# Feeding the first count-matrix sweep of a graph network from the end of the stage before, and a reciprocal put behind the splits of sweep 4

### What is the reference?

```python
x = ln(x + gated(x))     # weighted segment sums of both directions, a projection of 6 x 128 rows, sigmoid/tanh gate
x = ln(x + sage(x))      # 3 times: relu(mean over in-edges(x[src] + e_msg) @ Wl.T + bl + x @ Wr.T)
x = ln(x + gcn(x))       # 2 times: sum over in-edges, scaled by dinv = rsqrt(degree + 1) on both ends
x = ln(x + gcn_bn(x))    # once more, with a batch norm and relu
```

### Which lines change?

Three edits.

1. **Pieces.** SP issues the 10 DMAs of sweep 1's range 0 right after the last degree store, ahead of the epilogue's ranges 2 to 6; sweep 1's own place for them is empty. (The other branch waits for them first.)
2. **Halves.** `scale` and `unscale` of sweep 1 are set before the epilogue (`first_scale`). Piece j needs the tiles up to 5j+4, whose last one lies in `PIECE_RANGE[j]` = 1, 2, 3, 4, 6. Its halves are made in the epilogue's loop two ranges later, behind the gates, the root, the moments and the normalisation of that turn (turns 3, 4, 5, 6), and the last behind the loop. At sweep 1's start neither is left.
3. **Reciprocal.** In sweep 4 DVE takes the reciprocal of `ROW` behind the five remainders instead of ahead of the scale.

```diff
+    PIECE_RANGE = [((j + 1) * ROWS - 1) // WIDE for j in range(PIECES)]
+    SPLIT_AFTER = [[j for j in range(PIECES) if PIECE_RANGE[j] + 2 == r] for r in range(NR + 2)]
...
             for r in range(2):
                 load_epilogue(r)
             sp.wait_ge(S["deg_staged"], NR)
...
+            for j in range(PIECES):
+                load_counts(0, j)
...
                 if m:
                     sp.wait_ge(S["piece_used"], (m - 1) * PIECES + j + 1)
-                load_counts(m, j)
+                    load_counts(m, j)
...
+            def split_hi(p, j):
+                now = slice(j * ROWS, (j + 1) * ROWS)
+                act.activation(parts[:, 0, now], SRC[p][:, now], ACT.Copy, scale=scale[0:P, :]).then_inc(S["split_hi"], 1)
             for r in range(NR + 1):
                 if r < NR:
                     epilogue_gates(r)
                 if r:
                     deviations(0, r - 1)
+                if r == 0:
+                    act.wait_ge(S["first_scale"], 1)
+                for j in SPLIT_AFTER[r]:
+                    act.wait_ge(S["norm_ready"], NORM_AT[0, PIECE_RANGE[j]])
+                    split_hi(1, j)
+            for j in SPLIT_AFTER[NR + 1]:
+                act.wait_ge(S["norm_ready"], NORM_AT[0, PIECE_RANGE[j]])
+                split_hi(1, j)
...
+            def split_lo(p, j):
+                now = slice(j * ROWS, (j + 1) * ROWS)
+                f2 = lambda v: v.rearrange("p t f -> p (t f)")
+                dve.wait_ge(S["split_hi"], (p - 1) * PIECES + j + 1)
+                dve.scalar_tensor_tensor(out=f2(parts[:, 1, now]), in0=f2(SRC[p][:, now]), scalar=scale[0:P, :], in1=f2(parts[:, 0, now]),
+                                         op0=ALU.mult, op1=ALU.subtract).then_inc(S["split_lo"], 1)
+
+            dve.memset(scale, 1024.0)
+            dve.memset(unscale, 1.0 / 1024.0).then_inc(S["first_scale"], 1)
+            dve.wait_ge(S["first_scale"], 1)
             for r in range(NR + 1):
                 if r < NR:
                     moments(0, r)
                 if r:
                     normal(0, r - 1)
+                for j in SPLIT_AFTER[r]:
+                    split_lo(1, j)
+            for j in SPLIT_AFTER[NR + 1]:
+                split_lo(1, j)
...
-                if p == 4:
+                if p == 4 and wide:
                     dve.wait_ge(S["row_root"], 1)
                     link(dve.reciprocal(ROW[:, :], ROW[:, :]))
...
-                if wide:
+                if wide or p == 1:
                     return
                 for j in range(PIECES):
...
+                    split_lo(p, j)
+                if p == 4:
+                    dve.wait_ge(S["row_root"], 1)
+                    link(dve.reciprocal(ROW[:, :], ROW[:, :]))
```

More of the change, by code:

```diff
@@ L268, in build_gnn @@
                  "hi_ready lo_ready count_ready step_done turned in_read deg_read out_mm out_added deg_staged "
-                 "gates gate_used mv_ready std_ready norm_ready agr_ready agg_ready piece_used "
+                 "first_scale gates gate_used mv_ready std_ready norm_ready agr_ready agg_ready piece_used "
                  "link_s flag_ready scale_ready wE_ready max_ready split_hi split_lo w2_in deg_in row_in row_root row_ready "
@@ L399, in _, with load_counts @@
             sp.wait_ge(S["out_mm"], len(GROUPS))
+            def load_counts(m, j):
+                r = STEPS[m][1]
+                c0, w = RANGES[r][0] * P, RANGES[r][1] * P
+                for lo, hi in ((0, K0), (K0, P)):
+                    sp.dma_start(slot(m, j)[lo:hi], count_v[lo:hi, j * ROWS:(j + 1) * ROWS, c0:c0 + w]).then_inc(load_in[j], 16)
             for r in range(2):
@@ L404, in _ @@
             sp.dma_start(deg_d[:, q0_:q0_ + qw], deg_stage[(NR - 1) % 2][:, 0:qw]).then_inc(deg_kept[(NR - 1) % 2], 16)
-            def load_counts(m, j):
-                r = STEPS[m][1]
-                c0, w = RANGES[r][0] * P, RANGES[r][1] * P
-                for lo, hi in ((0, K0), (K0, P)):
-                    sp.dma_start(slot(m, j)[lo:hi], count_v[lo:hi, j * ROWS:(j + 1) * ROWS, c0:c0 + w]).then_inc(load_in[j], 16)
+            for j in range(PIECES):
+                load_counts(0, j)
             def load_wide(n):
@@ L446, in piece @@
                     sp.wait_ge(S["piece_used"], (m - 1) * PIECES + j + 1)
-                load_counts(m, j)
+                    load_counts(m, j)
             def degrees():
+                for j in range(PIECES):
+                    sp.wait_ge(load_in[j], 32)
                 for n in range(NS):
@@ L744, in begin @@
                     act.activation(ROW[:, :], ROW[:, :], ACT.Sqrt, bias=1.0).then_inc(S["row_root"], 1)
-                if wide:
+                if wide or p == 1:
                     return
-                if p == 1:
-                    act.wait_ge(S["norm_ready"], NORM_AT[0, NR - 1])
-                else:
-                    act.wait_ge(S["nat_ready"], NAT_AT[p - 1, NR - 1, RANGES[-1][1] - 1])
+                act.wait_ge(S["nat_ready"], NAT_AT[p - 1, NR - 1, RANGES[-1][1] - 1])
                 act.wait_ge(S["scale_ready"], p)
-                if p > 1:
-                    act.wait_ge(S["piece_used"], NR * (p - 1) * PIECES)
+                act.wait_ge(S["piece_used"], NR * (p - 1) * PIECES)
                 for j in range(PIECES):
-                    now = slice(j * ROWS, (j + 1) * ROWS)
-                    act.activation(parts[:, 0, now], SRC[p][:, now], ACT.Copy, scale=scale[0:P, :]).then_inc(S["split_hi"], 1)
+                    split_hi(p, j)
             def end(wide):
@@ L1520, in begin @@
                 else:
-                    dve.memset(scale, 1024.0)
-                    dve.memset(unscale, 1.0 / 1024.0).then_inc(S["scale_ready"], 1)
+                    dve.sem_inc(S["scale_ready"], 1)
                 dve.wait_ge(S["scale_ready"], p)
@@ L1527, in begin @@
                     dve.tensor_scalar(wE_s, wE[:, (p - 1) * D:p * D], scale, None, ALU.mult).then_inc(S["wE_ready"], 1)
-                if wide:
+                if wide or p == 1:
                     return
                 for j in range(PIECES):
-                    now = slice(j * ROWS, (j + 1) * ROWS)
-                    f2 = lambda v: v.rearrange("p t f -> p (t f)")
-                    dve.wait_ge(S["split_hi"], (p - 1) * PIECES + j + 1)
-                    dve.scalar_tensor_tensor(out=f2(parts[:, 1, now]), in0=f2(SRC[p][:, now]), scalar=scale[0:P, :], in1=f2(parts[:, 0, now]),
-                                             op0=ALU.mult, op1=ALU.subtract).then_inc(S["split_lo"], 1)
+                    split_lo(p, j)
+                if p == 4:
+                    dve.wait_ge(S["row_root"], 1)
+                    link(dve.reciprocal(ROW[:, :], ROW[:, :]))
             def end(wide):
```

### Where does the old version spend its time?

One profiled execution on the slowest core, in us unless ns is written; L12 is line 12 of the kernel. 1 busy time (PEld: TensorE's weight loads), 2 busy tenths in 40 slices (PEclk: granted clock), 3 DMA queues, 4 the chain that ended last, 5 costly groups with the idle time before them and its releaser, 6 DMA issues. The chain is left out here.

```text
span 3315.2 us, 37002 instructions
## 1 busy us (share of the span) xinstructions
PE 2562.0 (77%) x14593; PEld 1400.3 (42%) x14593; DVE 1677.6 (51%) x1848; ACT 1262.7 (38%) x2535; POOL 803.3 (24%) x611
## 2 busy tenths in 40 slices
PE   0551067777777777888888697998999978989896
PEld 0320033333333334444444443555555654555543
DVE  2540679999999994555545444102122242133313
ACT  0137067777777406666666422001011111122203
POOL 3000567777777722222222100000000000000000
PEclk9885589999999999999999898999999988999897
DMA  9999843333333309888898534534434424454362
GB/s 376 402 389 409 241 81 57 57 57 57 57 57 57 32 10 234 216 217 218 214 233 212 138 68 90 115 82 95 106 78 99 91 67 99 100 123 105 77 142 68
DMA packets 326008, 466.24 MB, mean 141 GB/s; under 512 B 106089, under 2 KB 261992, under 8 KB 325604
## 3 DMA queue, kind: packets, MB, share of 16 engines
q1 hardware_dynamic: 246445, 420.30, 46.9%
q0 software_dynamic: 57360, 0.92, 4.9%
q10 hardware_dynamic: 22023, 42.59, 4.0%
HBM read 313.97 MB, written 149.75 MB: 140 GB/s over the span
## 5 line engine op out<-in xcount | busy, mean ns | idle before, releaser
L1034 PE MATMUL psum<-FR 125*128 125x500 f16 (+1 forms) x4200 | 825.3, 355 | 40.9 <-DVE FR L1534 20.8
L505 POOL DMA_INDIRECT cell_mat<-ROW x391 | 619.6, 1585 | 536.3 <-DMA cell_mat<-SA 323.8
L884 PE MATMUL psum<-AR,Q 128*128 128x500 f16 (+1 forms) x2737 | 592.5, 356 | 184.0 <-DVE AR L1318 174.1
L1318 DVE TENSOR_SCALAR AR<-Q,ROW 128x3125 f16<-128x3125 f16 x391 | 721.4, 1902 | 7.0 <-PE psum L884 0.5
L1034 PEld LDWEIGHTS psum<-FR 125*128 125x128 f16 x4200 | 388.1, 98 | 451.8 <-issue 68.6
L884 PEld LDWEIGHTS psum<-AR,Q 128*128 128x128 f16 x2737 | 237.2, 98 | 455.5 <-DVE AR L1318 175.0
L1450 DVE SCALAR_TENSOR_TENSOR Q<-psum,small,ROW 128x1000 f32<-128x1000 f32 (+1 forms) x42 | 48.2, 1147 | 747.3 <-PE psum L1034 747.3
L1383 DVE SCALAR_TENSOR_TENSOR Q<-Q,small 125x1000 f16<-125x1000 f32 (+1 forms) x175 | 248.1, 1421 | 263.5 <-ACT Q L654 263.2
L654 ACT ACTIVATE Q<-Q,small 125x1000 f16<-125x1000 f32 (+1 forms) x175 | 262.2, 1499 | 116.7 <-DMA Q<-cell_mat 116.0
L928 PE MATMUL psum<-Q,FR 125*128 125x500 f16 (+1 forms) x1050 | 238.4, 365 | 77.9 <-DVE Q L1383 76.0
L982 PE MATMUL psum<-wl,Q 128*125 128x256 f32 (+1 forms) x1100 | 286.8, 401 | 5.7 <-ACT Q L700 3.0
(11 more groups left out here) (271 smaller groups left out, 2321.4 us busy)
## 6 DMA issues: line engine op xcount, KB each, us to landing
cell_mat<-SA SPq DMA_DIRECT2D x39, 3000.0 KB, 31.7
Q<-cell_mat SPq DMA_DIRECT2D x150, 703.1 KB
FR<-count_mat SPq DMA_DIRECT2D x180, 585.9 KB
AR<-cell_rows ACTq DMA_DIRECT2D x47, 640.0 KB
count_mat<-Q SPq DMA_DIRECT2D x150, 117.2 KB
AR<-in_edge_attr SPq DMA_DIRECT2D x13, 960.0 KB, 4.7
Q<-in_edge_attr SPq DMA_DIRECT2D x48, 256.0 KB
cell_mat<-ROW POOLq DMA_INDIRECT x391
```

The lines of the kernel that those rows point to most:

```text
L505: pool.indirect_dma_start(out=cell_mat, out_offset=bass.IndirectOffsetOnAxis(ap=at[c % VALS][:, k:k + 1], axis=0), in_=vals[c % VALS][:, k ...
L884: last = pe.matmul(a, own_attr, onehot[t % 3][:, t0:t0 + nt], start=t == 0, stop=t == ET - 1, skip_group_check=True)
L1034: last = pe.matmul(a[:, hh, 0:w], parts[:, c, t, f], slot(m, j)[:, i_, :], start=t == 0 and c == 0, stop=t == NT - 1 and c == 1, skip_grou ...
L1318: dve.tensor_scalar(onehot[t % 3], iota16, dst_c[:, t:t + 1], None, ALU.is_equal).then_inc(S["onehot_ready"], 1)
```

### How long did it take before?

| | us |
|---|---|
| runs before (3), median | 3320.58 (3318.75 to 3322.74) |
| profiled execution, first to last instruction (its span) | 3315.2 |
| PE / DVE / ACT / POOL busy in it | 2562.0 / 1677.6 / 1262.7 / 803.3 |

### What was predicted before the run?

PE bounds the epilogue and sweep 1, with its waits before sweeps 1 and 4 on the path. Gains 20.1 + 2.3 + 21.4 = 43.8 us from 3320.6 give 3276.8, say 3277 (3270 to 3287).

### What happened to the run time?

Change in run time: -1.3%.

| | us |
|---|---|
| before, median of 4 runs | 3321.66 (3318.75 to 3322.76) |
| after, median of 4 runs | 3277.68 (3277.25 to 3278.08) |
| ratio | 0.987 (95% interval 0.9858 to 0.9882) |
| predicted | 3277 (3270 to 3287) |

The change saves 44.0 us; 43.8 were forecast. In the changed kernel the lines have new numbers: PE's pieces are line 1046 (1034 before), the first reduction of a scale 1129 and 1530 (1117 and 1504), the halves 687 and 1449 (756 and 1534), the reciprocal 1559 (1502), the scaling of the sums 1476 (1450).

The account below looks back on a forecast made before the run.

Parts of the forecast that it names:

- The gap of sweep 1, 20.1 us: Between epilogue and sweep 1: late counts and late halves, two chains side by side; curing both gains 20.1 us.
- Costs in the epilogue at nothing: Epilogue: early counts and halves cost 0; ACT's half in turn 3 fits with 0.45 us to spare.
- Nothing late at sweep 1: Sweep 1's start: pieces, edge weights and range 1's load (2.7 us spare) ready in time; PE goes on at 2042.0.
- The clock at sweep 1's start, 2.3 us: Sweep 1's first 96 matmuls: 20.27 instead of 22.53 us without the idle gap; gain 2.3 us, between 0 and 2.3.
- Sweep 4's reciprocal, 21.4 us: Sweep 4's start: reduction at 2719.98 instead of 2741.37 with the reciprocal moved behind it; gain 21.4 us.
- The clock gives nothing here: Sweep 4's first 96 matmuls: no clock gain, as sweep 6's take 22.96 after its short pause, sweep 4's 23.01.
- Line 1476 late by 0.8 us, 5.8 us free: Sweep 4's first sums: DVE scales them 0.8 us late behind the reciprocal; 5.8 us free before PE's projection, cost 0.
- The median from the span: Whole kernel: runs' median put 5.4 us above the profiled span, 3320.6 against 3315.2, giving 3276.8 after the gain.
- new wait: Rival, sweep 1: range 1's pieces land late or early counts disturb epilogue loads; 1 to 5 us, 3278 to 3282, chance 0.12.
- The branch at the join: Rival, between epilogue and sweep 1: instruction fetch behind the branch costs 3.4 us, giving 3280; chance 0.04.
- Both parts of the change worked: Against the rival that only one half works, at sweep 1 or sweep 4: 21 to 22 us remain, about 3299; chance 0.05.
- the slower case: Rival, epilogue through sweep 1: clock falls to 1.2 GHz in a longer unbroken PE run, giving 3412; chance 0.03.

Follow-up runs that it names:

- experiment 1: Kernel before with only sweep 4's reciprocal put behind the remainders: 3299.92 us against 3320.98, ratio 0.9939.
- experiment 4: Kernel after with all five pairs of halves made behind the epilogue's loop instead of in it: 3287.01 us against 3320.98 for the kernel before.
- last version: Kernel after with filler matmuls: seven (sweep 2) or three before the first reduction, nine before the first piece of sweeps 2 to 6: 3263.99 us.
- experiments 2 and 3: 2: kernel before, only sweep 1's counts issued early, 3317.03 us; 3: kernel after, counts late and reciprocal ahead again, 3320.66; both against 3320.98.
- experiment 7: Kernel before with 42 filler matmuls in PE's gap before sweep 1: 3319.33 us against 3322.01, ratio 0.9994.
- experiment 9: Kernel after with fillers sized to the pauses of sweeps 2 to 6, three variants: 3274.15, 3266.33 and 3263.99 us.
- experiments 7 to 9: Filler matmuls in PE's pauses: kernel before, sweep 1's gap (3319.33 us); kernel after, sweeps 2 to 6, too many (3281.17, 3289.29), then fitted (3274.15, 3266.33, 3263.99).
- experiment 5: Kernel after with two extra 1000-column reciprocals (12.84 us) on DVE behind sweep 4's: 3286.27 us against 3321.65 for the kernel before.
- experiment 6: Kernel before with 84 filler matmuls in PE's gap before sweep 1, overfilling it: 3335.02 us, ratio 1.004.
- experiment 3: Kernel after with counts issued late and reciprocal ahead again, leaving only the early halves: 3320.66 us against 3320.98, ratio 0.9994.
- my first three fillers: 84 in sweep 1's gap, kernel before (3335.02 us); four and fourteen, then six and eighteen in later sweeps' pauses, kernel after (3281.17, 3289.29).

### Why was the prediction right, point by point?

The lengths of the first 96 matmuls of sweeps 1 to 6, which several points need (us):

| | 1 | 2 | 3 | 4 | 5 | 6 | sum |
|---|---|---|---|---|---|---|---|
| before | 22.53 | 21.87 | 22.69 | 23.01 | 22.31 | 22.96 | 135.4 |
| after | 20.43 | 22.81 | 23.06 | 22.09 | 22.00 | 22.81 | 133.2 |
| experiment 1 | 22.90 | 22.06 | 22.79 | 21.86 | 21.88 | 22.74 | 134.2 |
| experiment 4 | 22.56 | 21.88 | 22.70 | 21.79 | 21.85 | 22.73 | 133.5 |
| last version | 20.43 | 20.42 | 20.42 | 20.42 | 20.42 | 20.42 | 122.5 |

**The gap of sweep 1, 20.1 us: right,** and so was its cause. Two chains ran side by side; experiments 2 and 3 cure one each and get at most 4 us by the medians, the change cures both and gets 20.28 (20.50 to 0.22 from matmul to matmul). The smaller remark that curing the DMA alone would bring 3.3 us was too high in the trace (1.8), because the degrees landed later; by the medians it is 4, with an interval of 0.3 to 6.6.

**Costs in the epilogue at nothing: right.** PE's wait for the epilogue's own load is 9.4 us after and 9.7 before, so the early counts took nothing from it, and from the projection's first matmul to its last PE takes 136.3 us, within the 135.9 to 136.7 of the traces whose epilogue is as before. ACT in the kernel after, in the turn that I had worked out to leave 0.45 us:

```profile
1999.45 1.28 ACT L684 ACT_TABLE_LOAD   x1
2000.74 0.30 ACT L684 ACTIVATE small<-small 125x4 f32<-125x4 f32 x1
2000.95 1.35 ACT L687 ACTIVATE FR<-Q,small 125x1280 f16<-125x1280 f32 x1
2002.31 1.28 ACT L678 ACT_TABLE_LOAD   x1
2004.14 0.38 ACT L678 ACTIVATE gate<-psum 125x256 f32<-125x256 f32 x1 [0.55 <-PE psum L998]
```

The half fits with 0.55 us to spare. What these rows also show is the price of a table switch here: the root starts 1.29 us after its table load, so the load's own 1.28 us is all that the engine loses. The Trainium skill (ScalarE: Activation LUTs, What ACT_TABLE_LOAD costs) puts 1283 ns for the load, which agrees, and a further drain of about 1380 ns, which these rows do not show. With that figure of the page, twice in this turn, the half would by estimate not have fitted, and the next gate would have come about 2.2 us late.

**Nothing late at sweep 1: right.** The last two remainders in the kernel after, and behind them the edge weights:

```profile
2051.68 1.54 DVE L1449 SCALAR_TENSOR_TENSOR FR<-Q,small,FR 125x1280 f16<-125x1280 f32 x1
...
2055.18 1.55 DVE L1449 SCALAR_TENSOR_TENSOR FR<-Q,small,FR 125x1280 f16<-125x1280 f32 x1 [1.43 <-ACT FR L687]
2059.66 1.79 DVE L1516 TENSOR_SCALAR Q<-AR 96x3125 bf16<-96x3125 f32 x1 [2.93 <-DMA AR<-deg_d]
2061.36 0.34 DVE L1552 TENSOR_SCALAR gate<-wE,small 128x256 f32<-128x256 f32 x1
```

Piece 3 is ready at 2053.2 and PE comes to it 60 matmuls of 0.213 us after 2046.91, at about 2059.7; piece 4 is ready at 2056.7, needed at about 2063.9. The edge weights are ready at 2061.7, needed at 2067.17. The load of range 1's first piece, to which I gave 2.7 us of spare, ended no wait.

**The clock at sweep 1's start, 2.3 us: right, a little too large.** Measured 2.10. I had taken 96/100 of a range of 100 matmuls, 20.27; the row after is 20.43, since its last matmul is counted to its end, not to the start of the next. Experiment 7 shows that the clock is the cause, by keeping the gap and the load and filling PE's idle time.

**Sweep 4's reciprocal, 21.4 us: right.** 21.39 in the wait itself, 21.1 by the medians of experiment 1. The chain behind it is as long as I took it to be: from the reduction to the first piece 2710.08 - 2704.26 = 5.82 us. ACT is free 1.09 us before it writes the first half, and no load or root came in its place.

**"The clock gives nothing here": too small by 0.9 us in this trace, from a comparison that could not carry it.** Sweep 4's 96 matmuls took 22.09 instead of 23.01, and in experiments 1 and 4 21.86 and 21.79. I had compared with sweep 6, whose pause is the same and whose 96 took 22.96, and concluded that the start costs the same whatever the pause. Behind the pause in the kernel before:

```profile
2747.00:2752.00 5.00, 4.80 (x12) 1.78 (x13) 5.00 (x5) 3.41 (x3) 0.00 (x0) 0.50 0.00 0
```

The clock is at 0.50 (1.2 GHz) throughout; after, 2710 to 2715 stands at 0.65 (in the windows of experiment 9), part of it already at 2.4 GHz. The excess over 20.43 is 2.58 and 1.66 us. But the shorter pause is not shown to be the cause. In experiment 7 the reciprocal stands where it did before, PE waits the same 23.35 us for the reduction, and only sweep 1's start differs; yet sweep 4 starts so:

```profile
2754.72 21.76 PE L1037 MATMUL psum<-FR 125*128 125x500 f16 x96 [4.20 <-DVE FR L1537]
```

That is the shortest of sweep 4's starts without fillers. And the other sweeps of the kernel after moved too, with nothing changed in them: +0.94, +0.37, -0.31, -0.15. All six together are 2.2 us shorter, which happens to be what I had forecast for sweep 1 alone. The sum 20.28 + 21.39 + 2.17 = 43.8, as measured, is thus exact in its two large terms and lucky in the small one. What decides how much each start loses stays open here; experiments 7 to 9 show only that it vanishes when PE is not left idle.

**Line 1476 late by 0.8 us, 5.8 us free: right in kind.** It came about 1.5 us late: the 96 matmuls ended 0.9 us sooner than I had them, and with them the sums. PE also reached the projection sooner, 32.1 us behind the sweep's first matmul instead of 33.2. The slack fell from 5.8 to 4.15, and experiment 5 agrees with that: 12.84 us more of DVE cost PE a wait of 8.55.

**The median from the span: a harmless flaw.** I put the runs 5.4 us above the profiled span as if that were a fixed overhead. In the kernel after the profiled execution itself took 3277.98 us with a span of 3276.2, so 1.8 lies around a span. The profiled execution before would then have taken about 3317.0 (an estimate, 3315.2 + 1.8), which is 3.6 below the median of 3320.6: it was one of the faster ones, and its projection began early, at 1905.61. Since I took the difference from the median, the forecast did not suffer; compared span to span I would have found 39.0 and looked for 5 us that were never lost.

**The rivals.** No new wait stands in sweep 1. The branch at the join is taken by PE's sequencer 6.2 us ahead of the last matmul and takes the same 86 ns as in the earlier trace rows, at the program's end 3732:

```profile
L321 PEldq COMPARE_BRANCH  x1: 86/86/86, 2040.5 to 2040.5; - x1
...
L321 PEldq COMPARE_BRANCH  x1: 3732/3732/3732, 3257.2 to 3257.2; - x1
```

Both parts of the change worked: experiment 1 shows the reciprocal, the difference between it and the kernel after the other. And the slower case, a clock that falls in a long unbroken run, did not arise. PE waited for nothing from 1910.41 to 2242, 332 us where the trace before could show 204, and its windows from 1920 to 2240 stand at 1.00. The window of experiment 6 that spans the filled gap shows the same, at 310 us of 310 busy:

```profile
1930.00:2240.00 310.00, 310.00 (x1203) 171.12 (x1202) 88.27 (x196) 48.80 (x90) 0.00 (x0) 1.00 0.41 91
```

### What carries over to other kernels?

When an engine's gap has two chains behind it that end within a few us of each other, work out both dates before touching either: here one cure gave 4 us at most, the other 0, and both 22. A long operation that stands in front of a short chain only because it was written there can go behind it for its full length, if the slack of its own reader is read from the trace (here 4.15 us, past which it cost one for one). And where PE must pause for a few us between dense stretches, harmless matmuls sized to the pause from a measured row can pay although the pause stays: five starts gave 13.7 us by the medians, and with fillers half again as many or more the same idea lost it all.

### What did the runs show of the hardware that I had not expected?

- An f32 matmul of 128x256 stands in the trace as two records of 0.217 us (84 matmuls, 168 records, 36.42 us), which doubled the length of my first three fillers.
- Starts of a sweep after the two short pauses cost between 1.4 and 3.0 us over 20.43 for the same 96 matmuls (21.79 to 23.40 among the traces without fillers there), and after a change far upstream another start pays: with fillers before sweep 1 alone sweep 4's start took 21.76 (experiment 7) or 23.19 (experiment 6) against 23.01 before, each time behind a wait of 23.35 us.
- With fillers in the pauses every one of the six starts takes 20.42 or 20.43 us in five traces, whatever the DMA traffic beside it (208 GB/s at sweep 1's start in experiment 7, 20.44 us; 3 GB/s in 2252 to 2257 in the last version, at sweep 2's start).
- A table load of ACT cost 1.28 us and nothing further in a row of small operations.
- The stages before the epilogue vary by up to 10 us from one execution to the next (the projection begins at 1905.0 to 1914.7), which is more than most edits here are worth; the stretch behind them was 1409.6 and 1410.5 us in the two traces with the same waits (before, experiment 3).
